# First keys, clearing and first norm scales before the fed x in two attentions, and marks of empty rows written in contiguous pieces

### What is the reference?

```python
x = x + tanh(g_xattn[0]) * L0_xattn(layernorm(x), ctx, ctx)            # softmax, 16 heads
x = x + tanh(g_ffn[0])   * L0_ffn(layernorm(x))                        # 2 of 8 experts + a shared one
x = x + tanh(g_xattn[1]) * L1_xattn(layernorm(x), ctx, ctx, mask)      # linear attention
x = x + tanh(g_ffn[1])   * L1_ffn(layernorm(x))                        # 1 of 8 experts
x = x + tanh(g_xattn[2]) * L2_xattn(layernorm(x), ctx, ctx, mask)      # softmax, 16 heads
x = x + tanh(g_ffn[2])   * L2_ffn(layernorm(x))                        # 1 of 8 experts, capacity 768
x = x + tanh(g_xattn[3]) * L3_xattn(layernorm(x), ctx, ctx, mask, pad) # softmax, 16 heads
x = x + tanh(g_ffn[3])   * L3_ffn(layernorm(x))                        # dense
```

### What was edited?

- The seven writes of marks of empty rows address the buffer as `(p t) d` and no longer as `(t p) d`: each partition writes its 24 (or 16) rows of 516 bytes to one stretch of DRAM, where it wrote 24 stretches of 516 bytes.
- The fed attentions clear their buffers at the start of POOL's list, and the keys and values of batch 0, the scaling of the weights and the output bias are done at the start too, on all engines. In attention 2 POOL also spreads the keys of batch 0 before it adds the first group to x; in attention 3 behind it.
- The norm scales of the first group are made on DVE (`moments`), but for the power, which stays on POOL (`first_power`) and stands ahead of the second `feed_x`.
- In both fed attentions `norm_scales` of POOL now stands ahead of `feed_x` in a step in which both are done. Before it stood behind.

```diff
--- before.py
+++ after.py
@@ -241,12 +241,22 @@
                 part = slice(c * 8 * P, (c + 1) * 8 * P)
                 nc.vector.tensor_scalar(core.key_on[:, part], raw[:, part], core.pad[:, 0:1], core.pad[:, 1:2], ALU.mult, ALU.add).then_inc(key_ready, 1)
 
+            def first_scales():
+                dve.wait_ge(stats_old, BLOCK)
+                four = slice(0, BLOCK)
+                moments(nc, dve, first_part, 0, core.stats[:, 0:BLOCK * 6], core.mean[:, four], core.var[:, four], core.half_sum[:, four], core.half_gap[:, four])
+                nc.vector.tensor_scalar(core.var[:, four], core.var[:, four], EPS, None, ALU.add).then_inc(norm_ready, 1)
+
             for b in STEPS:
                 if fed and b == STEPS[0]:
+                    prepare()
+                    out_bias()
                     place_of_padding()
                     keys_on(0)
                 if fed and there(b + 7):
                     old_stats(b + 7)
+                if fed and b + 7 == BLOCK - 1:
+                    first_scales()
                 if fed and b in (0, 8, 16):
                     keys_on(b // 8 + 1)
                 if there(b - 4):
@@ -263,9 +273,9 @@
                     norm_x(b + 3)
                 if there(b - 4):
                     new_stats(b - 4)
-                if b == -3:
+                if not fed and b == -3:
                     prepare()
-                if b == -2:
+                if not fed and b == -2:
                     out_bias()
             dve.wait_ge(stats_new, NB)
 
@@ -305,14 +315,14 @@
                 nc.gpsimd.tensor_tensor(gap, st[:, :, 1], st[:, :, 4], ALU.subtract).then_inc(scale_part, 1)
                 nc.gpsimd.tensor_tensor(mean, st[:, :, 1], st[:, :, 4], ALU.add).then_inc(scale_part, 1)
                 nc.gpsimd.tensor_tensor(var, st[:, :, 2], st[:, :, 5], ALU.add).then_inc(scale_part, 1)
-                wait(pool, scale_part, 7 * g + 2)
+                wait(pool, scale_part, 7 * g - 5)
                 nc.gpsimd.tensor_tensor(gap, gap, gap, ALU.mult).then_inc(scale_part, 1)
                 nc.gpsimd.tensor_scalar(mean, mean, 0.5, None, ALU.mult).then_inc(scale_part, 1)
-                wait(pool, scale_part, 7 * g + 5)
+                wait(pool, scale_part, 7 * g - 2)
                 nc.gpsimd.tensor_scalar(gap, gap, 0.25 * D, None, ALU.mult).then_inc(scale_part, 1)
-                wait(pool, scale_part, 7 * g + 6)
+                wait(pool, scale_part, 7 * g - 1)
                 nc.gpsimd.tensor_tensor(var, var, gap, ALU.add).then_inc(scale_part, 1)
-                wait(pool, scale_part, 7 * g + 7)
+                wait(pool, scale_part, 7 * g)
                 nc.gpsimd.tensor_scalar(var, var, 1.0 / D, EPS, ALU.mult, ALU.add).then_inc(norm_ready, 1)
                 wait(pool, norm_ready, 2 * g + 1)
                 nc.gpsimd.tensor_tensor(rstd, var, core.minus_half[:], ALU.pow).then_inc(norm_ready, 1)
@@ -324,19 +334,24 @@
                     last = nc.gpsimd.memset(B.top[s][:], 0.0)
                 last.then_inc(zeroed, 1)
 
+            def first_power():
+                pool.wait_ge(norm_ready, 1)
+                nc.gpsimd.tensor_tensor(core.rstd[:, 0:BLOCK], core.var[:, 0:BLOCK], core.minus_half[:], ALU.pow).then_inc(norm_ready, 1)
+
+            clear()
             for b in STEPS:
-                if b == -3:
-                    clear()
-                if there(b + 1):
+                if fed and b == -7:
+                    spread_k(0)
+                if there(b + 1) and (b + 1 > 0 or not fed):
                     spread_k(b + 1)
                 if b == 0:
                     pool.wait_ge(bo_ready, 1)
                 if there(b):
                     bias_x(b)
+                if fed and there(b + 7) and (b + 7) % 4 == 3:
+                    norm_scales((b + 7) // 4) if b + 7 > 3 else first_power()
                 if fed and there(b + 8) and (b + 8) % 4 == 0:
                     feed_x((b + 8) // 4)
-                if fed and there(b + 7) and (b + 7) % 4 == 3:
-                    norm_scales((b + 7) // 4)
 
         @block.scalar
         def _(act):
@@ -347,7 +362,7 @@
 
             def keep_k_v(n):
                 wait(act, kv_ready, n + 1)
-                if there(n + 1):
+                if there(n + 1) and (n > 0 or not fed):
                     wait(act, xT_ready, n + 2)
                 wait(act, st_ready, 2 * (n - 3))
                 if n == 0:
@@ -378,7 +393,9 @@
             for b in STEPS:
                 if there(b - 2):
                     exponentials(b - 2, 1)
-                if there(b + 1):
+                if fed and b == STEPS[0]:
+                    keep_k_v(0)
+                if there(b + 1) and (b + 1 > 0 or not fed):
                     keep_k_v(b + 1)
                 if there(b + 2):
                     keep_x(b + 2)
@@ -417,7 +434,8 @@
 
             def keys_values(n):
                 wait(pe, ctx_in[n % 4], (n // 4 + 1) * 16)
-                wait(pe, xnT_out, n + 1)
+                if n > 0 or not fed:
+                    wait(pe, xnT_out, n + 1)
                 wait(pe, v_out, n)
                 ctxT = core.ctxT[n % 4]
                 for f in range(2):
@@ -427,7 +445,7 @@
             def turn_x(n):
                 wait(pe, xn_ready, n + 1)
                 wait(pe, xnT_out, n)
-                wait(pe, v_out, n - 1)
+                wait(pe, v_out, 1 if fed and n == 0 else n - 1)
                 nc.tensor.transpose(proj[:, 384:512], core.xn[n % 2][:], core.ident[:]).then_inc(xT_ready, 1)
 
             def queries(n):
@@ -465,21 +483,29 @@
                 wait(pe, o_out, n + 1)
                 nc.tensor.matmul(O[:, 256:384], core.oT[:], w.wo[:], start=True, stop=True).then_inc(y_ready, 1)
 
+            def mix_bias():
+                pe.wait_ge(bvb_ready, 1)
+                nc.tensor.matmul(O[:, 256:384], B.bvb[:], w.wo[:], start=True, stop=True).then_inc(bo_mixed, 1)
+
             for b in STEPS:
+                if fed and b == STEPS[0]:
+                    mix_bias()
+                    keys_values(0)
                 scores(b, 0, b - 2)
-                if there(b + 1):
+                if there(b + 1) and (b + 1 > 0 or not fed):
                     keys_values(b + 1)
+                if fed and b == -1:
+                    queries(0)
                 if there(b + 2):
                     turn_x(b + 2)
                 if there(b - 1):
                     subtract_top(b - 1)
                 if there(b - 4):
                     project_out(b - 4)
-                if b == -1:
-                    pe.wait_ge(bvb_ready, 1)
-                    nc.tensor.matmul(O[:, 256:384], B.bvb[:], w.wo[:], start=True, stop=True).then_inc(bo_mixed, 1)
+                if not fed and b == -1:
+                    mix_bias()
                 scores(b, 1, b - 2)
-                if there(b + 1):
+                if there(b + 1) and (b + 1 > 0 or not fed):
                     queries(b + 1)
                 if there(b - 3):
                     mix(b - 3)
@@ -541,7 +567,11 @@
                 nc.vector.tensor_scalar(B.bog[:], B.bog[:], core.gate[:, w.gate:w.gate + 1], None, ALU.mult).then_inc(bo_ready, 1)
 
             def keys_values(n):
-                wait(dve, projected, n + 1)
+                if n == 0:
+                    dve.wait_ge(kv_first, 1)
+                    dve.wait_ge(key_part, 1)
+                else:
+                    wait(dve, projected, n + 1)
                 wait(dve, kz_out, n)
                 nc.vector.scalar_tensor_tensor(out=core.k[:], in0=T[0][:, 0:P], scalar=w.bk[:, 0:1], in1=tile_of(core.key_on, n),
                                                op0=ALU.add, op1=ALU.mult).then_inc(k_out, 1)
@@ -590,14 +620,24 @@
                 dve.wait_ge(key_part, c + 1)
                 nc.vector.tensor_scalar(core.key_neg[:, part], core.key_on[:, part], -1.0, NEG, ALU.add, ALU.mult).then_inc(key_ready, 1)
 
+            def first_scales():
+                dve.wait_ge(stats_old, BLOCK)
+                four = slice(0, BLOCK)
+                moments(nc, dve, first_part, 0, core.stats[:, 0:BLOCK * 6], core.mean[:, four], core.var[:, four], core.half_sum[:, four], core.half_gap[:, four])
+                nc.vector.tensor_scalar(core.var[:, four], core.var[:, four], EPS, None, ALU.add).then_inc(norm_ready, 1)
+
             for b in STEPS:
                 if b == STEPS[0]:
+                    out_bias()
                     keys_on(0)
+                    keys_values(0)
                 if there(b + 8):
                     old_stats(b + 8)
+                if b + 8 == BLOCK - 1:
+                    first_scales()
                 if b in (0, 8, 16):
                     keys_on(b // 8 + 1)
-                if there(b + 1):
+                if there(b + 1) and b + 1 > 0:
                     keys_values(b + 1)
                 if there(b):
                     add_bias(b, 0)
@@ -613,8 +653,6 @@
                     norm_x(b + 4)
```

(32 more changed lines are left out.)

### Where does the old version spend its time?

One profiled execution on the slowest core, in us unless ns is written; L12 is line 12 of the kernel. 1 busy time (PEld: TensorE's weight loads), 2 busy tenths in 40 slices (PEclk: granted clock), 3 DMA queues, 4 the chain that ended last, 5 costly groups with the idle time before them and its releaser, 6 DMA issues. The chain is left out here.

```text
span 1632.0 us, 39848 instructions
## 1 busy us (share of the span) xinstructions
PE 1235.5 (76%) x14170; PEld 1006.4 (62%) x14170; DVE 1009.8 (62%) x2415; ACT 791.0 (48%) x2256; POOL 627.6 (38%) x889
## 2 busy tenths in 40 slices
PE   4998897692999338652384999996079399999878
PEld 3786686462999337542373777775079366666646
DVE  5786675441666467742254888874146499999733
ACT  1554452230766136620251555541056199999843
POOL 3222120274455215624575555520734534543100
PEclk9999898695999769965695999995589689999989
DMA  6118900011222330000224000000132200000001
GB/s 211 28 26 122 144 7 1 19 51 49 71 70 69 88 122 21 8 1 29 77 89 155 27 22 15 12 2 1 49 114 63 61 15 25 17 12 8 2 13 39
DMA packets 100914, 79.82 MB, mean 49 GB/s; under 512 B 11632, under 2 KB 94576, under 8 KB 99824
## 3 DMA queue, kind: packets, MB, share of 16 engines
q1 hardware_dynamic: 91760, 58.86, 14.7%
q0 software_dynamic: 8960, 18.43, 3.4%
HBM read 46.71 MB, written 30.55 MB: 47 GB/s over the span
## 5 line engine op out<-in xcount | busy, mean ns | idle before, releaser
L346 ACT ACTIVATE big<-bankS 128x1024 f32<-128x1024 f32 x128 | 131.1, 1024 | 196.0 <-PE bankS L413 196.0
L1500 POOL DMA_INDIRECT outputs<-big,places x152 | 146.5, 964 | 160.0 <-DVE big L1533 147.5
L1550 ACT ACTIVATE key_on<-bankS,b 128x128 f32<-128x128 f32 x528 | 153.5, 368 | 83.7 <-PE bankS L1568 83.6
L1513 DVE COPY big<-w_big 128x512 f32 (+1 forms) x152 | 61.0, 401 | 198.4 <-PEq L1430 84.9
L202 DVE TENSOR_REDUCE xnT<-bankS 128x8 f32<-128x1024 f32 x128 | 156.3, 1221 | 29.2 <-PE bankS L406 28.9
L406 PE MATMUL bankS<-kz,two 32*128 32x256 f32 x1024 | 153.5, 419 | 12.3 <-ACT two L375 5.0
L693 ACT ACTIVATE big<-big,top 128x128 f32<-128x128 f32 x512 | 152.9, 391 | 4.3 <-DVE top L563 4.3
L1568 PE MATMUL bankS<-key_on,big 128*128 128x128 f32 x1056 | 150.4, 284 | 3.3 <-issue 1.1
L1422 POOL DMA_INDIRECT rows_in<-key_neg,slots x128 | 123.4, 964 | 70.2 <-issue 37.8
L413 PE MATMUL bankS<-two 32*128 32x256 f32 x1024 | 148.0, 407 | 2.2 <-issue 1.1
L283 POOL TENSOR_TENSOR kz<-two 128x512 f32<-128x512 f32 x64 | 81.3, 1270 | 170.9 <-ACT two L356 168.4
(11 more groups left out here) (316 smaller groups left out, 3192.1 us busy)
## 6 DMA issues: line engine op xcount, KB each, us to landing
big<-rows_in SPq DMA_DIRECT2D x38, 258.0 KB, 2.8
rows_in<-key_neg SPq DMA_DIRECT2D x5, 1548.0 KB, 18.3
ctxT<-in_ctxT SPq DMA_DIRECT2D x96, 64.0 KB, 1.8
w_big<-in_w SPq DMA_DIRECT2D x2, 2304.0 KB, 11.0
big<-outputs SPq DMA_DIRECT2D x8, 512.0 KB, 4.1
back<-outputs SPq DMA_DIRECT2D x16, 256.0 KB, 3.5
w_big<-in_w SPq DMA_DIRECT2D x2, 2048.0 KB, 12.4
outputs<-big,places POOLq DMA_INDIRECT x152
```

What stands on the lines that cost most here:

```text
L346: nc.scalar.activation(B.probsT[n % 2][:, pair * 1024:(pair + 1) * 1024], ST[:], ACT.Exp).then_inc(expd, 1)
L1500: nc.gpsimd.indirect_dma_start(core.outputs, bass.IndirectOffsetOnAxis(ap=core.places[:, t:t + 1], axis=0), X.y[:, t % 8 * D:(t % 8 + 1) * ...
L1550: last = nc.scalar.activation(X.hT[t.in8 % 4][:, k * P:(k + 1) * P], S[t.slot][:, k * P:(k + 1) * P], w.act, bias=w.b1[:, bass.ds(e * C + ...
```

### How long did it take before?

| | |
|---|---|
| time, median of 3 | 1630.64 us (1628.78 to 1634.54) |
| profiled execution | 1633.75 us, span 1632.0 us |
| busy: PE, DVE, ACT, POOL | 76%, 62%, 48%, 39% of the span |
| granted PE clock, mean of the span | 0.87 |
| one batch of attention 0, undisturbed | 6.32 us from one `kz` (L283) to the next |
| moved by DMA, 160 to 200 us | 155 GB/s |
| attention 2: fetch issued, first `feed_x` done, first scores | 861.8, 867.3, 881.75 us |
| attention 2: first `norm_x` (L172) | 3.43 us, from 872.49 on; POOL clears (L322, L324) from 872.43 to 875.84 |
| attention 3: fetch issued, first `feed_x` done, first scores | 1278.9, 1284.4, 1298.53 us |
| attention 3: clearing on POOL (L669), first `norm_x` (L533) | 2.91 us, 2.92 us, started together |

### What was expected?

One chain of engines was taken to set the pace in three attentions, so changes there count almost whole. The terms summed as 1630.6 - 20 + 17.5 + 1 + 1.5 = 1630.6 us; likeliest 1630 us, range 1619 to 1641.

### Faster or slower?

The edit cost 0.79% of the run time.

The change made the kernel slower: 1642.5 us at the median of 12 runs against 1629.7 us before, ratio 1.0079 (95% interval 1.0054 to 1.0103), +12.8 us. Timed again beside an experiment, it gave 1.0075 (1.0047 to 1.0103). The forecast was 1630 us, range 1619 to 1641. Medians and ratios leave out two executions of twelve of the kernel with the earlier starts alone, which took 2519 and 6599 us.

A forecast was written before the change was run, and what follows sets the result against it.

The forecast's parts named there:

- Where the time is set: Attention 2: norm scales (3.0 us) ahead of the feed make DVE's 2.09 us wait 5 us; PE's scores hang on DVE's maxima.
- What one such wait costs: Attention 2: the added wait counts by its length in six groups, 6 x 2.9 = +17.5 us.
- strongest rival: Attention 2: longer waits also let PE's clock fall, some 1.5 us per group, giving 1640 us; slower overall had chance 0.30.
- The marks: Attention 0: eight batches lose 20.9 us while context loads queue behind the marks; whole loss taken as gone, -20 us.
- The start of attention 2: Gains 3.4 us of blocked normalization; keys ahead of the first feed and second feed behind the power give it back: +1.
- Attention 3: 3.0 us more on POOL makes a 0.7 us wait in five groups, +3.5; start gains about 2 us; together +1.5.

The follow-up runs named there:

- the kernel with the earlier starts alone: Changed kernel with feed ahead of norm scales from the second group on and marks in 516-byte pieces again: 1625.4 us, ratio 0.9977 to the kernel before.

### Why was the prediction wrong?

The main cause of the measured 12.8 us is one order of two jobs on GpSimd in attention 2. With the norm scales ahead of the feed of x, five groups of four batches take 31.7 us each instead of 26.7. That swap alone, made in attention 2 of the kernel before, made it 1.75% slower (ratio 1.0175, 1.0127 to 1.0224). With the order put back in both fed attentions of the changed kernel, what was left was 1.5% faster than the kernel before (0.985, 0.9803 to 0.9897).

- **Where the time is set: right.** The forecast said that in attention 2 VectorE already waits 2.09 us for the fed x at the head of its step and that 3.0 us of norm scales in front of the feed come on top of it. The wait measured 5.02 us in five groups and 4.94 in the first.
- **What one such wait costs: the step that failed.** The forecast counted the 2.9 us of added wait, six times, +17.5 us. Five of the groups cost 5.0 us more each, the first 1.4; the swap alone measured about +28 us. The missing 2.0 us of a group are TensorE's clock: behind the wait it stands idle for 3.37 us, the granted clock drops (0.76 and 0.81 as means of the next windows of 4 us), and the work behind the wait runs longer, a pair of score matmuls 0.64 instead of 0.38 us. With matmuls that nothing reads in place of the idle time, the clock stayed at 1.00 and a group took 29.65 us, the added wait alone. The forecast named this as its strongest rival, with 1.5 us for a group and 1640 us in all, and kept it out of the sum. It should have been in the likeliest case. In the kernel before, TensorE was idle for 0.47 us behind such a wait, at a clock of 1.00, and 2.9 us more make 3.4; and in attention 0 an idle time of 5.9 us (until 160.2 us) was followed by a granted clock of 0.63. The Trainium skill, TensorE: Matmul & The Clock Gate, section "What's actually happening", says that the half rate is the default and that activity releases it; the run with matmuls in the idle time agrees, with 1.00 against 0.76.
- **The marks: right in mechanism, a little high.** The forecast took the whole loss of attention 0, 20 us. In the profile eight batches fell from 71.4 to 50.7 us; with the marks changed alone the runs gave 17 us (12 to 23). The large pieces move at about 400 GB/s instead of 160, so the context loads behind them are in time.
- **The start of attention 2: wrong way.** The forecast gave +1 us, as it had the keys spread ahead of the first feed. That was a misreading of the steps: the keys stand in step -7, the feed in step -8. The first scores came 16.9 us after the first fetch instead of 20.0. The starts of both attentions alone gave a ratio of 0.9977 (0.9952 to 1.0002), so about -4 us where the forecast had -1 for both; that they gain at all is just inside the noise.
- **Attention 3: the size right within a microsecond, the way not.** The forecast had +3.5 us for the order, as a wait for the fed x, and -2 for the start. The profiles give 272.8 us for attention 3 with the new order and 270.2 without (+2.6), and about 271.5 with the old start and the old order, so -1.3 for the start. VectorE does not wait for the fed x there: the feed now runs while VectorE normalizes, and the normalization takes 1.23 instead of 0.34 us.

The misses of the marks (+3 us) and of the starts (-3 us) cancel by luck. Of the 12 us between 1630 and 1642 the mis-sized wait is by far the largest part, some 11 us (about 28 in place of 17.5).

Together: marks -1.05%, order in attention 2 +1.75%, order in attention 3 +0.16% (2.6 of 1630 us), starts -0.23%, sum +0.6%, against 0.79% and 0.75% measured. The intervals cover the rest. Which part carries it was not resolved.

### What carries over to other kernels?

When a helper engine does two jobs in a row and another engine waits for both, the one that is waited for first goes first. Here both were needed in VectorE's next step, the fed x at its head and the norm scales only near its end. Price a new wait by its length and by what TensorE's idle time behind it does to the clock: here 2.9 us of wait cost 5.0. Read the price of a DMA in short pieces at the engine that waits for the loads queued behind it: here they landed after 17.5 us instead of 3.5.

### What did the runs show of the hardware?

- Writes of 516 bytes to each stretch of DRAM moved about 160 GB/s, and single issues on SyncE's queue, of such writes and of loads behind them, took 7 to 12.5 us; the same bytes in pieces of 8 to 12 KB moved about 400 to 450 GB/s, and no two issues of such writes together took more than 2.1 us.
- Thirteen matmuls without use, 3.07 us of them, saved 2.0 us in each group of 31.7 us, since they kept the granted clock at 1.00 over a wait.
- The clearing on GpSimd, seven memsets in a row, held a VectorE operation for 3.43 us where VectorE started 0.06 us behind it in the kernel before. At the start of attention 2 in the changed kernel (836.41 us) VectorE started 0.04 us behind the same clearing, with another operation, and that took 0.62 us. What decides between the two was not tried.
- The same code lost or won 6 us at the start of attention 0 from one execution to the next, with the first eight score matmuls in 1.13 or in 2.08 us.
